# Two-layer graph network: last half tile in three transfers, updates three steps behind, last tiles in written order, second norm's division behind its product

**Trace summary.** One profiled execution on the slowest core, in us unless ns is written; L12 is line 12 of the kernel. 1 busy time (PEld: TensorE's weight loads), 2 busy tenths in 40 slices (PEclk: granted clock), 3 DMA queues, 4 the chain that ended last, 5 costly groups with the idle time before them and its releaser, 6 DMA issues.

```text
span 941.7 us, 14400 instructions
## 1 busy us (share of the span) xinstructions
PE 733.4 (78%) x3599; PEld 469.1 (50%) x3600; DVE 705.7 (75%) x2942; ACT 354.6 (38%) x1289; POOL 348.2 (37%) x417
## 2 busy tenths in 40 slices
PE   1277887778778777787677877787687799999997
PEld 1034544445445444455444544464455456666664
DVE  5766777677776776777766877677676689999997
ACT  1022344333443343434433343334335334444442
POOL 1012323322233222322332223222332677777771
PEclk9987999999988998989988999889999999999999
DMA  9999999999999999999999999999950456666662
GB/s 297 406 427 417 419 421 423 423 420 421 422 423 420 422 417 423 417 401 418 411 423 416 407 419 408 410 406 421 415 200 30 133 165 179 185 184 185 183 183 79
DMA packets 67700, 321.99 MB, mean 342 GB/s; under 512 B 12984, under 2 KB 46867, under 8 KB 51232
## 3 DMA queue, kind: packets, MB, share of 16 engines
q1 hardware_dynamic: 44160, 293.88, 76.7%
q0 software_dynamic: 13056, 17.43, 7.6%
q10 hardware_dynamic: 10400, 9.74, 3.1%
HBM read 306.09 MB, written 17.07 MB: 343 GB/s over the span
## 4 chain that ended last, share of the span: by engine, by line
DMA 63%; PE 11%; DVE 8%; issue 8%; POOL 6%; SPq 2%; ACT 1%; POOLq 0%; ACTq 0%; DVEq 0%
DMA big<-in_adj_dram 60%; PE p_pack L733 10%; POOL big L1008 6%; SPq L269 2%; DMA big<-row_table,lists 2%; DMA x_rows<-in_x_dram 1%; DVE big L1230 1%; DVE big L1223 1%; DVE map_all L1213 1%; DVE big L1213 1%; PE p_u L1071 1%; DVE p_cnt L1204 0%; DVE big L1176 0%; ACT big L1099 0%; PE p_row L718 0%
## 5 line engine op out<-in xcount | busy, mean ns | idle before, releaser
L733 PE MATMUL p_pack<-big,pack_w 128*128 128x512 fp8e5 x1024 | 290.4, 432 | 142.2 <-DMA big<-in_adj_dram 129.5
L322 POOL DMA_INDIRECT h0g<-h_table,nbr x192 | 192.1, 1000 | 472.6 <-ACT nbr L565 395.6
L733 PEld LDWEIGHTS p_pack<-big,pack_w 128*128 128x128 fp8e5 x1024 | 100.2, 103 | 282.3 <-issue 196.5
L1008 POOL DMA_INDIRECT big<-row_table,lists x144 | 146.1, 1014 | 56.7 <-issue 40.5
L393 DVE MAX8 tops<-p_pack 128x8 f32<-128x256 f32 x128 | 48.9, 424 | 129.6 <-PE p_pack L733 129.2
L533 ACT ACTIVATE nbr<-keys 128x1 uint32<-128x1 f32 x64 | 13.0, 203 | 350.1 <-DVE keys L428 350.1
L692 PE MATMUL p_u<-wselfT,big 128*128 128x256 f32 x256 | 69.3, 395 | 0.0
L718 PE MATMUL p_row<-w_gat_and_heads,big 128*128 128x264 f32 x256 | 67.7, 387 | 0.6 <-ACT rows L609 0.6
L665 PEld LDWEIGHTS p_u<-beyond,mapT_all 128*128 128x128 f32 x256 | 46.7, 230 | 18.4 <-issue 7.4
L397 DVE FIND_INDEX8 found<-tops,p_pack 128x8 uint32<-128x256 f32 x128 | 52.6, 423 | 0.0
L692 PEld LDWEIGHTS p_u<-wselfT,big 128*128 128x128 f32 x256 | 47.4, 206 | 4.2
(11 more groups left out here) (170 smaller groups left out, 1417.9 us busy)
## 6 DMA issues: line engine op xcount, KB each, us to landing
big<-in_adj_dram SPq DMA_DIRECT2D x128, 2048.0 KB, 18.3
row_table<-rows ACTq DMA_DIRECT2D x64, 132.0 KB, 9.8
big<-row_table SPq DMA_DIRECT2D x32, 264.0 KB, 3.1
x_rows<-in_x_dram SPq DMA_DIRECT2D x8, 1024.0 KB, 13.0
out_dram<-big SPq DMA_DIRECT2D x24, 256.0 KB, 2.6
h0g<-h_table,nbr POOLq DMA_INDIRECT x192, 6.3
big<-row_table,lists POOLq DMA_INDIRECT x144, 3.2
out_dram<-wselfT SPq DMA_DIRECT2D x8, 256.0 KB
```

Of the source, the lines that this page charges most:

```text
L322: nc.gpsimd.indirect_dma_start(out=h0g[r][:, j:j + 1], out_offset=None, in_=h0_dram[:, :], in_offset=bass.IndirectOffsetOnAxis(ap=nbr[r][: ...
L733: last = nc.tensor.matmul(p_pack[:], pack_w[:, block_no, :], low_bytes(n % HALVES)[:, i, :], start=(block_no == 0), stop=(block_no == BLOC ...
L1008: nc.gpsimd.indirect_dma_start(out=dst, out_offset=None, in_=row_dram[:, :], in_offset=bass.IndirectOffsetOnAxis(ap=lists[r][:, n:n + 1], ...
```

**Old kernel.**

| | before |
|---|---|
| median of 3 runs | 943.96 us (943.68 to 945.45) |
| the profiled execution, own time / span | 943.72 us / 941.7 us |
| PE, DVE, ACT, POOL busy | 78%, 75%, 38%, 37% |
| chain that ended last | DMA 63%, PE 11%, DVE 8%, issue 8%, POOL 6% |
| mean DMA rate 190 to 640 us | 412 to 422 GB/s |
| last `adj` transfer lands | about 703.8 us |
| first gather of the second stage | 732.51 us |
| mean granted TensorE clock | 0.933 |

**Task.**

```python
h = relu(layernorm(x))
s = adj @ h[:, 0]                                     # one sum for each row
x = x + relu(h @ w_self.T + s[:, None] * w_neigh.sum(1)[None, :])
h = relu(layernorm(x))
Wh = (h @ W).reshape(n, 4, 64)
sl, sr = einsum('nhd,hd->nh', Wh, a_l), einsum('nhd,hd->nh', Wh, a_r)
e = leaky_relu(sl[:, :, None] + sr.T[None], 0.2)      # kept where adj + eye > 0
x = x + elu(einsum('nhm,mhd->nhd', softmax(e, 2), Wh).reshape(n, 256))
```

**Change tried.** The last half tile of `adj` comes in three transfers of four, two and two column blocks, each packed when it is there. `first_product`, `update` and what follows run one or two steps less behind the loading. The update's `x` is formed with its row sum by `accum_out`; the second norm becomes `relu(x - mean)`, with no need of the deviation, and the division by the deviation is the scale of the copy of the product's rows out of PSUM. For the last tiles the loops end and each engine's steps are written out one by one; there, VectorE centres the last tile itself. The dense count has nine steps instead of eleven and stands among the last steps. The second stage's left scores are prepared for 62 tiles before the last two tiles' scores are there, and for those two behind them. ScalarE makes the second stage's first lists before it writes the last rows.

```diff
+                    if n == 2 * TILES - 1:
+                        for i, (b, e) in enumerate(LAST_PIECES):          # (0, 4), (4, 6), (6, 8)
+                            sp.dma_start(A[n % HALVES][:, b * WIDE:e * WIDE],
+                                         adj_tiles[:, tile_of(num(k, r)), s * HALF + b * WIDE:s * HALF + e * WIDE]
+                                         ).then_inc(last_in[i], 16)
+                        continue
...
+            def update_x(k, r):
+                t = num(k, r)
+                upd(nc.vector.scalar_tensor_tensor(x_tile(k, r), y, 0.0, x_tile(k, r), ALU.max, ALU.add, accum_out=xsum[r][:]), t, 3)
                 if later_round(k):
                     wait_alone(dve, g_ready, t - RING + 1)
+                nc.vector.tensor_scalar(nm1[r][:], xsum[r][:], -1.0 / D, None, ALU.mult).then_inc(mean_ready, 1)
+            def centre(k, r):
+                t = num(k, r)
+                dve.wait_ge(mean_ready, t + 1)
+                dve.wait_ge(g_turned, t - 1)
+                nc.vector.tensor_scalar(g[t % 2], x_tile(k, r), nm1[r][:], 0.0, ALU.add, ALU.max).then_inc(g_ready, 1)
...
-            run(dve, (name_extras, 2), (update, 4), (map_extras, 1), (norm, 4), (search, 0), (sort, 0), (mark, 0))
+            run(dve, (name_extras, 2), (update_y, 3), (update_x, 3), (update_stats, 3), (map_extras, 1), (norm, 3),
+                (search, 0), (sort, 0), (mark, 0), until=LAST)
+            at_tile(LAST - 2, name_extras)
+            at_tile(LAST - 3, update_y)
+            at_tile(LAST - 1, map_extras)
+            at_tile(LAST - 3, update_x)
+            at_tile(LAST - 1, name_extras)
+            at_tile(LAST, search, sort, mark)
+            at_tile(LAST - 3, update_stats)
+            at_tile(LAST, map_extras)
+            at_tile(LAST - 3, norm)
+            at_tile(LAST, name_extras)
+            at_tile(LAST - 2, update_y, update_x, update_stats)
+            at_tile(LAST - 1, update_y, update_x)
+            at_tile(LAST - 2, norm)
+            at_tile(LAST - 1, update_stats)
+            vector_count_dense(dve)
+            at_tile(LAST - 1, norm)
+            at_tile(LAST, update_y, update_x, centre, update_stats, norm)
...
-                nc.scalar.activation(g[t % 2], x_tile(k, r), ACT.Relu, bias=nm1[r][:], scale=rs1[r][:]
-                                     ).then_inc(g_ready, 1)
+                nc.scalar.activation(g[t % 2], x_tile(k, r), ACT.Relu, bias=nm1[r][:]).then_inc(g_ready, 1)
...
-                nc.scalar.copy(rows[t % 2][:], p_row[:, 0:ROW]).then_inc(row_copied, 1)
+                act.wait_ge(norm_ready, t + 1)
+                nc.scalar.activation(rows[t % 2][:], p_row[:, 0:ROW], ACT.Copy, scale=rs1[r][:]).then_inc(row_copied, 1)
...
-            run(act, (list_neighbours, 1), (count_extras, 1), (keep_maps, 2), (pick_extras, 2),
-                (first_norm, 2), (copy_hT, 3), (copy_gT, 5), (deviation, 4), (write_rows, 6), (second_norm, 4))
+            run(act, (keep_maps, 2), (copy_gT, 4), (copy_hT, 2), (list_neighbours, 1), (count_extras, 1), (write_rows, 4),
+                (pick_extras, 2), (second_norm, 3), (deviation, 3), (first_norm, 1), until=LAST)
+            ...
+            for r in range(RING2):
+                scalar_list_rows(act, 0, r)
+            at_tile(LAST - 1, write_rows)
+            at_tile(LAST, copy_gT, deviation, write_rows)
...
-                if t >= TILES - 2:
+                if t == LAST:
                     stay_busy(p_pack, 4)
...
-                    if n == 2 * TILES - 1:
-                        stay_busy(p_cnt, 10)
...
-            run(pe, (spread_extras, 2), (turn_first, 3), (sum_flags, 3), (first_product, 4), (turn_second, 5), (table_product, 6),
-                (pack_first, 0), (first_places, 1), (pack_second, 0))
+            run(pe, (spread_extras, 2), (turn_second, 4), (turn_first, 2), (first_product, 3), (table_product, 4),
+                (pack_first, 0), (first_places, 1), (pack_second, 0), until=LAST)
+            ...
+            at_tile(LAST, last_piece(0), last_piece(1))
+            at_tile(LAST - 1, spread_extras)
+            at_tile(LAST, last_piece(2))
+            ...
+            at_tile(LAST, first_places, spread_extras, turn_first, sum_flags)
+            ...
+            at_tile(LAST, first_sum)
+            at_tile(LAST - 1, table_product)
+            at_tile(LAST, turn_second, table_product)
...
+        def vector_redo_dense_sums(dve):
+            vector_list_dense(dve)
+            dve.wait_ge(sl_kept, WHOLE)                                   # WHOLE = TILES - 2
+            vector_left_scores(dve, table_step, 0, WHOLE)
...
-            (the left scores of all tiles)
+            vector_left_scores(dve, table_step, WHOLE, TILES, begun=3)
```

More of the change, by code:

```diff
@@ L183, in preln_gnn_gat_kernel @@
         rs1 = ring("rs1_", [P, 1])
+        xsum = ring("xsum", [P, 1])
         nm1 = ring("nm1_", [P, 1])
@@ L198, in preln_gnn_gat_kernel @@
         adj_in = [sem(f"adj_in{i}") for i in range(HALVES)]
+        last_in = [sem(f"last_in{i}") for i in range(3)]
         unloaded, pack_begun = sem("unloaded"), sem("pack_begun")
@@ L247, in step @@
                             stage(k + (r - lag) // depth, (r - lag) % depth)
-                for t in range(total + max(lag for _, lag in stages)):
+                for t in range(total + max(lag for _, lag in stages) if until is None else until):
                     step(t // depth, t % depth)
@@ L251, in preln_gnn_gat_kernel, with at_tile @@
         num, later_round, run = steps(RING, TILES)
+        LAST = TILES - 1
+        LAST_PIECES = ((0, 4), (4, 6), (6, 8))
+        def at_tile(t, *stages):
+            for stage in stages:
+                stage(t // RING, t % RING)
         def tile_of(t):
@@ L479, in map_extras, with upd, update_y @@
                 step(nc.vector.scalar_tensor_tensor(mapT[t % 2][:], at_place, above[r][:], from_first[r][:], ALU.is_lt, ALU.mult), 4)
-            def update(k, r):
+            def upd(ins, t, n):
+                ins.then_inc(upd_step, 1)
+                wait_alone(dve, upd_step, t * UPD + n)
+            def update_y(k, r):
                 t = num(k, r)
-                def step(ins, n):
-                    ins.then_inc(upd_step, 1)
-                    wait_alone(dve, upd_step, t * UPD + n)
@@ L489, in update @@
                 wait_alone(dve, u_ready, t + 1)
                 dve.wait_ge(h0_in[r], (k + 1) * 16 * LISTS)
[L491 to L494, removed]
+                upd(nc.vector.tensor_tensor(stot[r][:], h0g[r][:, 0:1], p_first[:, D:D + 1], ALU.add), t, 1)
@@ L495, in update @@
+                upd(nc.vector.scalar_tensor_tensor(y, vsum[:], stot[r][:], p_first[:, 0:D], ALU.mult, ALU.add), t, 2)
+            def update_x(k, r):
+                t = num(k, r)
+                upd(nc.vector.scalar_tensor_tensor(x_tile(k, r), y, 0.0, x_tile(k, r), ALU.max, ALU.add, accum_out=xsum[r][:]), t, 3)
                 if later_round(k):
                     wait_alone(dve, g_ready, t - RING + 1)
+                nc.vector.tensor_scalar(nm1[r][:], xsum[r][:], -1.0 / D, None, ALU.mult).then_inc(mean_ready, 1)
@@ L612, in write_rows @@
                 nc.scalar.copy(sl_all[:, tile_of(t), :], rows[t % 2][:, SL:SL + HEADS]).then_inc(sl_kept, 1)
-            run(act, (list_neighbours, 1), (count_extras, 1), (keep_maps, 2), (pick_extras, 2),
-                (first_norm, 2), (copy_hT, 3), (copy_gT, 5), (deviation, 4), (write_rows, 6), (second_norm, 4))
+            run(act, (keep_maps, 2), (copy_gT, 4), (copy_hT, 2), (list_neighbours, 1), (count_extras, 1), (write_rows, 4),
+                (pick_extras, 2), (second_norm, 3), (deviation, 3), (first_norm, 1), until=LAST)
+            at_tile(LAST - 2, keep_maps)
+            at_tile(LAST - 4, copy_gT)
+            at_tile(LAST - 2, copy_hT)
+            at_tile(LAST - 1, list_neighbours, count_extras)
+            at_tile(LAST - 4, write_rows)
+            at_tile(LAST - 2, pick_extras)
+            at_tile(LAST - 1, first_norm)
+            at_tile(LAST - 3, second_norm)
+            at_tile(LAST - 1, pick_extras, keep_maps)
+            at_tile(LAST - 3, copy_gT)
+            at_tile(LAST - 1, copy_hT)
+            at_tile(LAST, first_norm, list_neighbours, count_extras)
+            at_tile(LAST - 3, deviation, write_rows)
+            at_tile(LAST, pick_extras, keep_maps, copy_hT)
+            at_tile(LAST - 2, second_norm, deviation, copy_gT)
+            at_tile(LAST - 1, second_norm)
+            at_tile(LAST - 2, write_rows)
+            at_tile(LAST - 1, copy_gT, deviation)
+            for r in range(RING2):
+                scalar_list_rows(act, 0, r)
+            at_tile(LAST - 1, write_rows)
+            at_tile(LAST, copy_gT, deviation, write_rows)
         def tensor_fill_lists(pe):
@@ L684, in first_product, with first_weights @@
             def first_product(k, r):
+                first_weights(k, r)
+                first_sum(k, r)
```

(126 more changed lines are left out.)

32 lines of the change are left out of this document (14 added, 18 removed).

**Forecast.** The prediction took the adjacency stream to set the pace for most of the span, leaving only the drain to win. Three drain terms put the last rows 6.5 us earlier: 943.96 - 6.5 = 937.5, put forward as 937.3 us, range 933 to 942.

**After the run.** Slower: a run takes 9.5% more time than it did.

The changed kernel takes 1034.13 us (median of four executions; three of them lie between 1032.71 and 1035.52) against 943.86 us: a ratio of 1.0947, 95% interval 1.0922 to 1.0973, so 90 us slower.

A forecast was written before the change was run, and what follows sets the result against it.

The forecast's parts named there:

- Outside the drain I add nothing: First stage ahead of the drain, where `adj` streams: the change was taken to cost nothing there, 0 us.
- The strongest way to the other side: First stage: TensorE waits for a 6.3 us gather before packing; 0.2 us over a tile gives 950 us; slower: chance 0.07.
- The drain, 6.5 us: Between the last `adj` transfer and the second stage's first gather: last rows copied near 722.9 us, 6.5 us earlier.
- The third term: Drain, last update's begin to last row copy: division riding on the copy makes it about 3.8 us instead of 6.6.
- The second: Drain, last tile's names: another tile's names and update moved out from between its sort and map, about 1.7 us less.
- The first term: Drain, last half tile split: two of eight matmuls remain behind the last landing, about 1.5 of 1.96 us saved.
- The second stage moves whole: Second stage: same work, only starting earlier, with nothing taken back for the bigger score preparation.

**Why the prediction was wrong.**

**The outcome and its cause.** 937.3 us were forecast and 1034.13 measured, 90 us slower than before instead of 6.5 faster. The main cause is a loop of dependencies in every step of the first stage, the one that streams `adj` tile by tile; it closes through ScalarE's queue. In the new order ScalarE writes an older tile's rows before it hands over the ids that the next gather needs. The rows wait for a table product, and that product stands on TensorE behind a sum that waits for the previous tile's gather. One gather latency (6.3 us), with the sum, the product, the row copy, the id copy and the issue behind it, therefore passes in series for every tile: 11.89 us a tile against 10.38 before, 95 us over the stage. The lower clock that came with the waits made the sum and the product in this loop slower; by an estimate that is about a third of the 95 us, as is said below. With the two entries on ScalarE swapped, and nothing else, the kernel took 944.99 us beside 946.38 for the one before (ratio 0.9996, 0.9976 to 1.0016). With the sum put behind the product on TensorE instead, it took 941.93 us (0.9954, 0.9937 to 0.9971).

The Trainium skill's page "TensorE: Matmul & The Clock Gate", in the table at its head, gives ScalarE a strict first-in-first-out queue. The trace agrees: the ids were ready on VectorE at 501.09, and the id copy, which waited for nothing else, ran at 503.83, behind the row copy of 502.84 that had waited for TensorE.

**"Outside the drain I add nothing": the step that failed.** The forecast put the change's cost in the stream, ahead of the drain (the stretch from the last pack of `adj` to the second stage), at nothing; it measured 95 us. The diff changed the order on TensorE and ScalarE, and the lags, in nearly all of the 64 tiles, and the forecast costed only the last ones. It took the busy stream, 412 to 422 GB/s in the profile before, as proof that nothing else could set the pace. That profile could not show it: there ids went out ahead of the row copy, and the sum ran a whole step later than now.

**"The strongest way to the other side": the right suspect in the wrong loop.** The forecast named the wait for a gather of 6.3 us before TensorE may pack on, and added a loop over two tiles (sort, names, gather, product, two packs) to about 20 us against 20.5 that the stream needs for them (20.8 by the pace of 10.38 us a tile), with 950 us if it ran over. That loop exists. With the two entries swapped, one stretch of two tiles took 21.8 us along search, ids, gather and packs, TensorE waited 1.4 us a tile for gathers, and the time was still that of before. But the forecast's loop went by the data alone and left out ScalarE's queue, and with it the loop of one step, which took 11.89 us a tile. A chance of 0.07 for slower was far too low for a latency put within half a microsecond of the period.

**The drain, 6.5 us.** The second stage was to begin that much earlier, by three terms. The mechanism was in part right and the sizes too large. From the last pack's end to the last row copy it is 20.4 us in the changed kernel and 725.67 - 706.54 = 19.1 us with the two entries swapped, against 23.5 before: 3.1 and 4.4 us gained where 5.0 were forecast. The last row copy with the entries swapped:

```profile
725.67 0.48 ACT L648 ACTIVATE rows<-p_row,rs 128x264 f32<-128x264 f32 x1 [1.05 <-PE p_row L786]
```

The third term came as forecast: from the last update's begin to the last row copy it was 3.9 us in both kernels, 3.8 forecast, 6.6 before. The second, 1.7 us for the last tile's names, did not in the changed kernel: they came 9.35 us behind the last pack's end, 9.09 before and 8.07 with the entries swapped. The changed kernel and the one with the entries swapped differ here by about as much as the six filling matmuls ahead of the last map's product do, 2.72 us at half clock in the former and 1.46 at full clock in the latter. The first term, 1.5 us for the split transfer, did not come at all: in both kernels TensorE reached the last piece late, with its data there. Its two matmuls began without a wait for the transfer, and with the entries swapped the last pack ended at 706.54, not earlier than the 705.89 of before. The sum itself, 943.96 - 6.5, is 937.5; the 937.3 that was put forward is not its rounding, and nothing hangs on it. With the loop cut, the whole kernel gained 1.4 us (entries swapped; the interval does not exclude none) or 4.5 us (sum behind the product) over the 946.38 us of the one before on the same chip, not 6.5.

**"The second stage moves whole": right.** From its first gather to the end it took 208.8 us against 209.2, and the larger preparation of scores did not hold it back.

**Not the clock by itself, and not the new operations.** The granted clock fell from 0.933 to 0.88. Twelve filling matmuls a tile in TensorE's wait brought it to 0.951, and the time only from 1034.13 to 1026.01 us. They gave 0.5 us a tile back in sum and product and took 0.4 us, where they outlasted the gather; so the clock's share in the loss is an estimate, some 0.5 x 63 = 32 us. The row sum, the scaled copy and the shorter norm are all in the 944.99 us of the swap. Work inside the loop, in turn, is dear: an idle ScalarE copy of 0.49 us a tile added 54.8 us ahead of the ids (one execution), and nothing that shows behind them (941.58 us beside 944.21, one execution each).

**What to carry to other kernels.**

When a change reorders the steps of a software pipeline or shortens its lags (how many steps behind the loading each runs), walk every cycle of waits through all in-order queues, not only the data's own path. For each engine, ask what the entry ahead of the one that starts a long latency waits for. If that latency returns to its own start within one step, latency plus everything on the way must fit into one period, however idle the engines are.

Let the entry that starts the longest latency go first in its queue, and the one that needs its result go last. Either of the two alone was worth 90 us here.

**What the runs showed of the hardware that was not expected.**

A loop that is bound by latency is stretched by the clock, too, and its waits come with a lower clock. In the changed kernel, between 507 and 521 us, the granted clock was 0.63, TensorE waited 5.95 us for a gather, and the product in the loop took 2.0 us instead of 1.0. With the idle copy in the loop, which held the ids back by 0.40 us, the clock fell further, from 0.82 to 0.87 to 0.76 to 0.80 in the stream, and each tile cost 0.9 us more (54.8 / 61). That the longer wait lowered the clock is argued from this order of things, not shown by a run of its own.

A ScalarE copy of 0.49 us held back the next instruction by 0.40 us (500.78 to 501.18 us in that run): in a chain, starts are to be compared, and not durations to be added up.

A gather of 128 values landed after 2.1 us at the least and 6.3 in the median. Over the kernels measured the median stayed between 6.2 and 6.4, whether the stream ran at 416 GB/s or at 330. Once the stream was over, the last six gathers of the changed kernel (799 to 815 us) landed in a median of 2.3 us. The Trainium skill's page "DMA: Bandwidth & Descriptors" (Anatomy of one DMA) puts the fixed cost of a transfer from GpSimd at about 2 us. The trace agrees for the landings once the stream was over, 2.3 us in the median; in the stream, the measured 6.3 us is what a plan has to use.
